# Row maxima of attention from six terms in four column strips, and no second copies of queries and keys

## The edit

`find_max` now takes all six terms, 96 rows, from `qs` and `ks` themselves. A max unit is no longer two matmuls of 64 x 128 but two halves (512 keys each) of four matmuls, one for each strip of 32 queries, in the same tiles as the scores. Halves of max units and score units alternate: score, half, score, half, and so on, four of each in a step, and the values at its end. `qd` and `kd`, in both buffers, and their loads are gone; a group takes 18 loads (`GROUP_LOADS`) instead of 26.

```
 GROUPS = HEADS // GH
 MAXES = GH * SEQ // P // HALVES
-GROUP_LOADS = (HALVES + 1) * len(Q_TERMS) + 2 * PEAK_TERMS
+GROUP_LOADS = (HALVES + 1) * len(Q_TERMS)
...
         sp.dma_start(into["ks"][r, heads, :], part(1, K_TERMS[i])).then_inc(loaded, 16)
-        if i < PEAK_TERMS:
-            r = slice(PEAK_ROWS + i * HD, PEAK_ROWS + (i + 1) * HD)
-            sp.dma_start(into["qd"][r, heads, :], part(0, Q_TERMS[i])).then_inc(loaded, 16)
-            sp.dma_start(into["kd"][r, heads, :], part(1, K_TERMS[i])[:, :, BANK:]).then_inc(loaded, 16)
...
-                        at = half * BANK + unit % HTILES * P
+                        at = unit % HTILES * P
                         count = step * M_STEP + m
                         pe.wait_ge(max_free, p * PAIR * M_STEP + count + 1)
-                        nc.tensor.matmul(psM[count % MRING][:, 0, :], qs[buf][0:PEAK_ROWS, half, hh, unit % HTILES * P:(unit % HTILES + 1) * P],
-                                         ks[buf][0:PEAK_ROWS, hh, 0:BANK], start=True, stop=True)
-                        nc.tensor.matmul(psM[count % MRING][:, 1, :], qd[buf][PEAK_ROWS:P, hh, at:at + P],
-                                         kd[buf][PEAK_ROWS:P, hh, :], start=True, stop=True).then_inc(max_scored, 1)
-                        yield
+                        for n in range(HALVES):
+                            for q in range(P // HP):
+                                last = nc.tensor.matmul(psM[count % MRING][q * HP:(q + 1) * HP, n, :],
+                                                        qs[buf][0:DATA_ROWS, half, hh, at + q * HP:at + (q + 1) * HP],
+                                                        ks[buf][0:DATA_ROWS, hh, n * BANK:(n + 1) * BANK], start=True, stop=True)
+                            if n == HALVES - 1:
+                                last.then_inc(max_scored, 1)
+                            yield
...
-                        score(p, step, (0, 1))
-                        next(units, None)
-                        score(p, step, (2, 3))
-                        next(units, None)
+                        for hh in range(GH):
+                            score(p, step, (hh,))
+                            next(units, None)
```

More of the change, by code:

```diff
@@ L52 @@
 DATA_ROWS = HD * len(Q_TERMS)
-PEAK_TERMS = 4
-PEAK_ROWS = HD * PEAK_TERMS
 ROWS = DATA_ROWS + PARTS
@@ L120, in build @@
         stacks["ks"] = keep_stack("ks0", [ROWS, HEADS, SEQ], BF16)
-        stacks["qd"] = keep_stack("qd0", [P, HEADS, SEQ], BF16)
-        stacks["kd"] = keep_stack("kd0", [P, HEADS, BANK], BF16)
         stacks["vs"] = keep_stack("vs0", [P, TOKT, HEADS, VW])
@@ L825, in sem @@
             return ctx.enter_context(nc.semaphore("b_" + name))
-        second = {"qs": sb("qs1", [ROWS, HALVES, HEADS, BANK], BF16), "ks": sb("ks1", [ROWS, HEADS, SEQ], BF16),
-                  "qd": sb("qd1", [P, HEADS, SEQ], BF16), "kd": sb("kd1", [P, HEADS, BANK], BF16)}
+        second = {"qs": sb("qs1", [ROWS, HALVES, HEADS, BANK], BF16), "ks": sb("ks1", [ROWS, HEADS, SEQ], BF16)}
         into = [stacks, second]
-        qs, ks, qd, kd = ([i[name] for i in into] for name in ("qs", "ks", "qd", "kd"))
+        qs, ks = ([i[name] for i in into] for name in ("qs", "ks"))
         vs = [stacks["vs"], sb("vs1", [P, TOKT, HEADS, VW])]
```

## What the kernel has to compute

```
q = _ln(silu(xn) @ w_q + b_q, g_q, be_q) * inner ** (-0.5)
k = _ln(silu(xn) @ w_k + b_k, g_k, be_k)
v = silu(xn) @ w_v + b_v
w = jax.nn.softmax(jnp.einsum('bhid,bhjd->bhij', qh, kh), axis=-1)
o = jnp.einsum('bhij,bhjd->bhid', w, vh)
```

## The kernel as it stood

| | |
|---|---|
| median of 3 runs | 1218.09 us (1213.06 to 1218.91) |
| profiled execution | 1214.78 us, its span 1213.0 us |
| granted TensorE clock over the span | 0.915 of full speed |
| TensorE busy | 1021.1 us, 84% |
| VectorE busy | 984.6 us, 81% |
| ScalarE busy | 761.1 us, 63% |
| GpSimd busy | 222.4 us, 18% |
| moved by DMA | 97.25 MB |

### One profiled run, no edit

One profiled execution on the slowest core, in us unless ns is written; L12 is line 12 of the kernel. 1 busy time (PEld: TensorE's weight loads), 2 busy tenths in 40 slices (PEclk: granted clock), 3 DMA queues, 4 the chain that ended last, 5 costly groups with the idle time before them and its releaser, 6 DMA issues. The chain is left out here.

```text
span 1213.0 us, 24549 instructions
## 1 busy us (share of the span) xinstructions
PE 1021.1 (84%) x9072; PEld 448.6 (37%) x9072; DVE 984.6 (81%) x2004; ACT 761.1 (63%) x1414; POOL 222.4 (18%) x321
## 2 busy tenths in 40 slices
PE   0585673727999999999999999999999858898878
PEld 0564563601222222222222222222222225857566
DVE  4579798868888888888888888888898338879794
ACT  0357565723777777777777777777777844251432
POOL 6776857330000000000000000000000002202020
PEclk9976676756999999999999999999999987989899
DMA  3232947893473553644636546454400231313011
GB/s 70 68 103 88 206 122 89 162 221 38 61 104 51 77 88 53 86 76 68 97 50 85 80 68 79 68 85 62 75 19 18 65 122 55 105 52 98 23 35 36
DMA packets 92058, 97.25 MB, mean 80 GB/s; under 512 B 26289, under 2 KB 64758, under 8 KB 91958
## 3 DMA queue, kind: packets, MB, share of 16 engines
q1 hardware_dynamic: 80950, 86.46, 38.7%
q0 software_dynamic: 2560, 5.25, 3.3%
q10 hardware_dynamic: 8448, 4.20, 1.1%
HBM read 61.36 MB, written 34.08 MB: 79 GB/s over the span
## 5 line engine op out<-in xcount | busy, mean ns | idle before, releaser
L1089 DVE TENSOR_REDUCE b_neg_max<-psM 128x1 f32<-128x1024 f32 x512 | 603.1, 1219 | 83.6 <-PE psM L995 83.6
L1064 ACT ACTIVATE prob<-psS 128x512 f32<-128x512 f32 x1024 | 528.5, 605 | 173.4 <-PE psS L1012 173.4
L1012 PE MATMUL psS<-qs,ks 99*32 99x512 bf16 x4096 | 337.7, 386 | 11.0 <-ACT prob L1064 4.9
L1026 PE MATMUL psO<-prob,vs 128*17 128x512 f32 x2048 | 268.6, 598 | 0.2 <-ACT prob L1064 0.2
L993 PE MATMUL psM<-ks,qs 64*128 64x512 bf16 x512 | 204.3, 399 | 29.8 <-PEq L859 15.0
L1012 PEld LDWEIGHTS psS<-qs,ks 99*32 99x32 bf16 x4096 | 111.2, 95 | 282.2 <-ACT prob L1064 211.2
L995 PE MATMUL psM<-kd,qd 64*128 64x512 bf16 x512 | 204.3, 399 | 0.0
L891 POOL CAST mpart<-b_neg_max 128x16 bf16<-128x16 f32 x32 | 6.3, 196 | 650.5 <-DVE b_neg_max L1089 642.4
L993 PEld LDWEIGHTS psM<-ks,qs 64*128 64x128 bf16 x512 | 47.5, 93 | 202.9 <-issue 145.3
L326 POOL DMA_INDIRECT emb<-in_table,idx x80 | 80.4, 1005 | 34.0 <-issue 18.0
L1285 ACT ACTIVATE y_t<-c_psT 128x512 f32<-128x512 f32 x16 | 9.6, 597 | 87.6 <-PE c_psT L1345 87.6
(11 more groups left out here) (132 smaller groups left out, 1134.3 us busy)
## 6 DMA issues: line engine op xcount, KB each, us to landing
qk_parts<-qk_part SPq DMA_DIRECT2D x48, 256.0 KB, 4.0
qs<-qk_parts SPq DMA_DIRECT2D x192, 64.0 KB, 4.4
ks<-qk_parts SPq DMA_DIRECT2D x96, 128.0 KB, 5.1
qd<-qk_parts SPq DMA_DIRECT2D x64, 128.0 KB, 4.6
o_cols<-ot SPq DMA_DIRECT2D x32, 256.0 KB, 6.5
qs<-mpart_t SPq DMA_DIRECT2D x384, 1.0 KB, 1.7
v_rows<-vrow SPq DMA_DIRECT2D x16, 272.0 KB, 11.7
vs<-v_rows SPq DMA_DIRECT2D x8, 544.0 KB, 7.0
```

The lines of the kernel that those rows point to most:

```text
L1012: last = nc.tensor.matmul(psS[unit % SRING][q * HP:(q + 1) * HP, :], ks[buf][0:ROWS, GH * gb + hh, tile * P + q * HP:tile * P + (q + 1) * HP],
L1026: last_mm = nc.tensor.matmul(psO[HP * hh:HP * hh + VW, :], vs[buf][:, tile, GH * gb + hh, :], prob[step % PRING][:, hh, :], start=tile == ...
L1064: nc.scalar.activation(prob[step % PRING][:, hh, :], psS[unit % SRING][:, :], ACT.Exp).then_inc(score_free, 1)
L1089: nc.vector.tensor_reduce(neg_max[e % 2][:, unit:unit + 1], psM[count % MRING][:, :, :], AX.XY, ALU.max, negate=True).then_inc(max_free, 1)
```

## On the chip

The kernel now needs 1.1% less time.

The changed kernel takes 1201.7 us (median of four runs, 1200.7 to 1203.2) against 1216.7 for the kernel before beside it: a ratio of 0.989, 95% interval 0.987 to 0.991. So it is faster, by 15 us where 20 were forecast.

What follows compares the result with a forecast made beforehand. It took TensorE to bound the kernel, losing 0.43 us a step to four tile changes. Terms -17, -3.8, -2.9, +1, +1.5 and +0.8 summed to -20.4, from 1216.4 to 1196 us, range 1186 to 1206; forecast's chance 0.70.

Steps and rivals of the forecast that it cites:

- The step: Plain attention steps: eight slots of 0.216 and a value product of 0.87 make 2.60 against 2.67, -17 us (-10 to -29).
- no change: Rival, attention step: slots of 0.225 leave the step as it was; only other terms, -3.4, some 1213 us; chance 0.13.
- open weights: Rival, attention step: weights do not load beside running matmuls, eight times 0.10 a step, about 1390 us; chance 0.02.
- Does another engine hold it: Attention step: ScalarE does not hold the fourth score, now in slot 7; VectorE is next in line, cover about 0.1 us.
- VectorE's ring: Rival: psM's two buffers are taken 0.43 us longer, TensorE waits in slot 6; step 2.75, about 1232 us; chance 0.09.
- Ends of sets: Every 8 steps, at psO's copy: only 0.10 of the late exponentials' 0.25 shows; 27 x 0.14 = -3.8 us (0 to -6.5).
- End of the embedding: Last stores before attention: 8 fewer loads on SyncE, 3.4 us less ahead of them; -2.9 us (0 to -3.2).
- SyncE comes up against VectorE: Embedding's end: VectorE's last parts at 251.76 and three issues of 0.43 put SyncE's end at 253.1 at best.
- Lead-in: Max units alone before the first scores, low clock: 1.18 us each instead of 1.14; in all +1 us (0 to +2.5).
- Placing: Maxima into qs through SyncE: chain needs 9.2 to 9.9 and has 9.65; +1.5 us for 31 sets (-1 to +4).
- the issues should come nearer the short end: Placing: with a third of loaded bytes gone, a set's 12 issues come nearer 7.56 us than 8.27.
- The reciprocal: One 3.34 us operation on VectorE between reductions, whose idle time falls from 0.32 to 0.25 a step: +0.8 us (0 to 1).

Runs made afterwards that it cites:

- the earlier transposition: Changed kernel with VectorE's transposition of a finished set of maxima moved between its step's two reductions, 1.2 us earlier: 1195.0 us, ratio 0.984 to the kernel before.
- the loads kept: Changed kernel with the loads of the second copies of queries and keys put back, into buffers nothing reads: 1204.1 us, ratio 0.991 to the kernel before.
- the old order: Changed kernel, still in strips, with both halves of a max unit together: two scores, unit, two scores, unit, values; 1213.9 us, ratio 0.999 to the kernel before.
- GpSimd's waits: Changed kernel with 300 already satisfied waits on GpSimd behind each split of a set of maxima: 1204.2 us, ratio 0.992 to the kernel before.

## Looking back

### Why the prediction was right, and where not

- *The step.* Right: 2.60 forecast, 2.607 measured, by the slot that was read from three units in a row at the stage's end (0.216 and a value product of 0.87; measured 0.218 and 0.86). Eight in a row run at the same pace. The rivals *no change* (0.225) and *open weights* are out: a step of 2.607 leaves 0.218 a slot, and the weights of every unit load with the unit before. They share their rows of the array, so the rule that was weighed ("TensorE: Matmul & The Clock Gate" of the Trainium skill, Part 3, The mechanism) does not hold for strips, by the rows of this kernel as by the earlier trace rows. The same section also allows loads into a background weight buffer; whether these are such loads, no run shows.
- *Does another engine hold it.* Right, and nearly all of the gain hangs on it: with the fourth score in slot 6 instead of 7 the same strips give a step of 2.673. VectorE's ring did not become the bound; VectorE waits 0.26 a step. The cover of 0.1 us was not used up: by the single records a pair of reductions ends at 508.32, and the weights that need its buffer load at 508.43. Only at the ends of passes of `pair`, which the sum left out without a reason, do exponentials and reductions hold TensorE longer than before, by 1.0 us in all.
- *Ends of sets.* Right, 0.149 a place where 0.14 was forecast.
- *End of the embedding.* Half. The step that failed is "SyncE comes up against VectorE": only these two queues were followed to the end of the stage. SyncE did come in at 252.98, 3.3 earlier; GpSimd's drain, 8.5 us long, ended 0.8 ahead of the stage's start in the trace before and was not looked at.
- *Lead-in.* Right within half a us: 18 reductions take 21.38 instead of 20.45.
- *Placing.* The direction was right and the size not, 2.7 where 1.5 was taken, still within the stated -1 to +4. The time that the chain has was right (9.65). Its length, taken as 9.2 to 9.9, is 9.3 to 10.2 in 29 of the 31 sets, and 10.6 in one, whose 12 issues took only 7.46 but whose weights waited 2.9 us for the last transfer instead of 1.2. The choice within the range failed: "the issues should come nearer the short end" with fewer loads. They did not; 7.56 is the length in the lead-in, and in the stage 8.2 is the mean with or without the second copies.
- *The reciprocal.* The sum put 0.8 for the shorter idle times of VectorE. The stop alone costs 2.6 now against 1.8 before, which is that 0.8; the other 1.7 are the clock's fall behind an idle TensorE, which the trace before does not have. The traces with the earlier transposition and with the loads kept have the same stop and no fall, so that these 1.7 are partly this execution's bad luck.

The steps that carried the gain held. The 6.4 us between the two sums are small terms: the reciprocal 1.7, the embedding's end 1.5, the placing 1.2, the ends of passes 1.0, the plain steps 0.7 and the lead-in 0.5, less 0.2 at the ends of sets. The measured time lies in the stated range, in its upper quarter.

### What to carry to other kernels

Where two kinds of matmul alternate, give them the same tile on both sides, even if one of them then does work that it could leave out; but lay the new slots over the old waits first, since a gap that goes may only uncover the wait behind it, as it did with the old order here. When the steps of a loop get shorter, look at each chain that had a whole number of steps to finish in: here a transposition 1.2 us earlier took the waits at the starts of sets from 4.3 us to 0.06. And at the end of a stage follow every engine to its last row, drains among them.

### What the runs showed of the hardware

- A change of tile costs 0.108 to 0.111 us, whether columns change (32 to 128) or rows (64 to 99); in strips of 32 and 17 columns, 96, 99 and 128 rows are no change to each other. Behind a change the weights load with their own matmuls, without one with the unit before.
- GpSimd's drain at the end of the embedding takes 8.53 to 8.54 us, 8.94 in the one kernel where its last operation is another.
- Waits that are already satisfied cost TensorE about 25 ns each in the open, 1.19 us for 48.
- The clock fell to 1.2 GHz behind a stand of 2.15 us in two traces (for 3.4 us in the changed kernel, 6.8 with GpSimd's waits), and did not behind 2.15 and 2.16 in two others (loads kept, earlier transposition).
